# Opening the score banks ahead of K, V's projection behind the scores, and early normalisation in a fused Perceiver block

## The chip, the cores and the metric

The kernel runs on one core of one Trainium2 chip. The metric is the device time of one launch in microseconds (us). The kernel before took 88.11 us (median of three runs, 88.07 to 88.12).

## The reference

Two batches of 64 tokens with 1024 features pass through three stages, each with a layer norm ahead of it and a residual around it. The change touches the second.

```python
x = x + fake_quant(layernorm(x)) @ fake_quant(ctx_4096)           # [2,64,1024] x [2,1024,1024]
x = x + attention(layernorm(x), Wq, Wk, Wv, Wo)                   # 32 query heads, 8 key heads of width 32
x = x + ffn(layernorm(x), int8 weights, scales, bias, LoRA)

# attention
q, k, v = x @ Wq.T, x @ Wk.T, x @ Wv.T                            # Wq 1024x1024, Wk and Wv 256x1024
q, k = rope(q), rope(k)
scores = where(causal, q @ k.T / sqrt(32), min)                   # each key head serves 4 query heads
attn = softmax(scores)
out = (attn @ v) @ Wo.T
```

## The kernel before, in words

The program is written out by hand: each engine has one list of instructions, and semaphores say what an instruction waits for. An engine works through its list in order, so an instruction that waits holds up everything behind it. There is no scheduler.

The 2 x 64 tokens fill the 128 partitions. SyncE issues all large loads in one queue: the context, then the weights of K (`wk`), half 0 of the queries' weights (`wq[0]`, `wq[1]`), V's (`wv`), half 1 of the queries' weights (`wq[2]`, `wq[3]`), then those of the output (`wo`) and the feed-forward stage.

The attention is done in two halves, `a` = 0 and 1, of 16 query heads and 4 key heads each. PE's list runs, after the first stage and the transposes of the normalised tokens: K for both halves (`project` into bank `KP`, 8 steps of 256 columns), the queries of half 0 (`queries(0, ...)`, 8 steps of 512 columns into `QP`), the transposes of K, V (`project` into `VP`, 8 steps of 256 columns), the transposes of the rotated queries (`transpose_queries(0)`), the scores, and so on. A step in float32 shows in the trace as two matmul records, so 8 steps read as x16. DVE rotates K and the queries (`rotate`, lines 599 to 612) when their projections are done; the transposes wait for that.

The scores of a half lie in four PSUM banks, `SCO`. `open_scores(r)` writes the causal mask into bank `r` with one matmul (line 800), and the 32 matmuls of `scores(a)` add to it (line 822). DVE then takes the row maxima and subtracts them (`shift`, lines 630 and 632, two banks at a time), ACT takes the exponentials (line 389), PE transposes these (`transpose_exp`, line 833), ACT copies the transposes back (`take_pT`, line 394), and `attend(a)` multiplies them by V (line 846).

The exponentials are not normalised before that. DVE sums them (line 638), inverts the sums (641) and spreads the inverses (644); PE transposes these (`transpose_inverse`, line 854), ACT copies them (398), and DVE multiplies the result of `attend` by them (`normalise`, line 651), which gives `cT`, the operand of the output projection (`output`, line 869). The projection of half 1's queries (`queries(1, k0, k1)`, line 795) is cut into pieces that stand between these steps in PE's list and occupy PE while DVE and ACT work. In spare time ACT and DVE also sum the rows of the output weights (`sum_wo`, `row_sum`), for the mean of the next norm.

`keep_warm(n, spare)` issues n matmuls whose result nobody reads.

Of the kernel before, what the change touches and what calls it, by code (L numbers as in the profile page):

```python
# [13 lines left out]
P = 128  # L14
B, T, E = 2, 64, 1024
KT = E // P
HALF = 512
# [11 lines left out]
UNITS = B * KT  # L29


WARM_A, WARM_B, WARM_0, WARM_1 = 9, 3, 2, 4

F32 = mybir.dt.float32
F32R = mybir.dt.float32r
# [32 lines left out]
def build(nc, x, ctx_in, ctx_last, params, consts, wk_in, wv_in, wq_in, wo_in, qwT, aT, bT, bias, scales, out):  # L68
    with ExitStack() as es:
        def sb(name, shape, dt):  # L70
            return es.enter_context(nc.sbuf_tensor(name, shape, dt))

        def sem(name):
            return es.enter_context(nc.semaphore(name))
# [48 lines left out]
        rmax = sb("rmax", [P, A, R, G], F32)  # L123
        rsum = sb("rsum", [P, A, R, G], F32)
        rinv = sb("rinv", [P, A, R, G], F32)
        ripS = x0r[:, :].rearrange("p (a i t) -> p a i t", a=A, i=G)
        rinvX = sb("rinvX", [P, A, HALF], F32)
        lora = sb("lora", [P, P], F32R)
        bTs = sb("bTs", [P, E], F32)
        aTs = sb("aTs", [P, KT, LORA_R], F32)  # L130
# [33 lines left out]

        XT = [None, [bank[0], bank[6], bank[1]], [bank[2], bank[3], bank[4]]]
        XP = [bank[2], bank[3]]
        QP, KP, VP = bank[7], bank[5], bank[6]
        KTP, QTP = bank[0], [bank[1], bank[7]]
        SCO = [bank[2], bank[3], bank[4], bank[5]]
        score_pairs = [banks[:, (2 + 2 * j) * HALF:(4 + 2 * j) * HALF].rearrange("p (r n) -> p r n", r=2)  # L170
                       for j in range(2)]
        PTP = [bank[2], bank[4]]
        CTP, RIP = [[bank[0], bank[1]], [bank[3], bank[5]]], [bank[6], bank[7]]
        WOP = [bank[0], bank[1], bank[6]]
        FFP = [bank[5], bank[7], bank[1]]
        LDP = bank[0]
# [60 lines left out]
        s_pT = sem("pT_ready")  # L237
        s_c = sem("attention_done")
        s_sum = sem("rowsum_ready")
        s_inv = sem("rinv_ready")  # L240
        s_rX = sem("rinvX_ready")
        s_rt = sem("rinv_transposed")
# [82 lines left out]
        def _(act):  # L325
# [57 lines left out]
            def take_queries(a):  # L383
                act.wait_ge(s_qt, a + 1)
                nc.scalar.activation(qT[:, 4 * a:4 * a + 4, :], QTP[a][:, :], ACT.Copy).then_inc(s_qT, 1)

            def exponent(a, j):
                act.wait_ge(s_sub, 2 * a + j + 1)
                nc.scalar.activation(eS[:, a, 2 * j:2 * j + 2], sS[:, a, 2 * j:2 * j + 2], ACT.Exp,
                                     scale=float(DH) ** -0.5).then_inc(s_exp, 1)  # L390
# [2 lines left out]
                act.wait_ge(s_pt, 2 * a + j + 1)  # L393
                nc.scalar.activation(pT[:, a, 2 * j:2 * j + 2], PTP[j][:, :], ACT.Copy).then_inc(s_pT, 1)

            def take_inverse(a):
                act.wait_ge(s_rt, a + 1)
                nc.scalar.activation(ripS[:, a], RIP[a][:, :], ACT.Copy).then_inc(s_rip, 1)

            def sum_wo(k):  # L400
                act.wait_ge(s_wo[k // 2], 16)
                if k >= 3:
                    act.wait_ge(s_ws, k - 2)
                nc.scalar.activation(unused[k % 2], wo[:, k, :], ACT.Copy,
                                     accum_out=wo_sum[:, k:k + 1]).then_inc(s_ws, 1)

            take_queries(0)
            act.wait_ge(s_v, 1)
            act.wait_ge(s_nw, 8)
            for b in range(B):  # L410
                toks = slice(b * T, (b + 1) * T)
                for x in range(2):
                    nc.scalar.activation(v2[x * T:(x + 1) * T, b, :], VP[toks, 0:2 * P], ACT.Copy,
                                         scale=rs[toks, 1, 4:5]).then_inc(s_v2, 1)
            sum_wo(0)
            exponent(0, 0)
            exponent(0, 1)
            take_pT(0, 0)
            take_pT(0, 1)
            take_inverse(0)  # L420
            for k in (2, 3, 4):
                sum_wo(k)
            take_queries(1)
            sum_wo(5)
            exponent(1, 0)
            exponent(1, 1)
            take_pT(1, 0)
            take_pT(1, 1)
            take_inverse(1)
# [43 lines left out]
        def _(dve):  # L473
# [144 lines left out]
            rotate(1, QP[:, :], qr[:, 0:HALF], rot[:, 0:HALF], 16)  # L618

            def row_sum(k):  # L620

# [13 lines left out]
            def inverse_sums(a):  # L635
                for j in range(2):
                    dve.wait_ge(s_exp, 2 * a + j + 1)
                    nc.vector.tensor_reduce(rsum[:, a, 2 * j:2 * j + 2], eS[:, a, 2 * j:2 * j + 2], AX.X,
                                            ALU.add).then_inc(s_sum, 1)
                dve.wait_ge(s_sum, 2 * a + 2)  # L640
                nc.vector.reciprocal(rinv[:, a], rsum[:, a]).then_inc(s_inv, 1)
                dve.wait_ge(s_inv, a + 1)
                by_head = rinv[:, a].rearrange("p r i -> p i r").unsqueeze(3).to_broadcast([P, G, R, DH])
                nc.vector.tensor_copy(rinvX[:, a, :].rearrange("p (i r d) -> p i r d", i=G, d=DH),
                                      by_head).then_inc(s_rX, 1)

            def normalise(a):
                dve.wait_ge(s_c, a + 1)
                dve.wait_ge(s_rip, a + 1)
                for x in range(2):  # L650
                    nc.vector.tensor_tensor(cT[:, 4 * a + x:4 * a + 4:2, :],
                                            CTP[a][x][:, 0:2 * P].rearrange("p (m t) -> p m t", m=2),
                                            ripS[:, a, x:G:2, :], ALU.mult).then_inc(s_cT, 1)

            shift(0, 0)
            shift(0, 1)
            inverse_sums(0)
            row_sum(1)
            normalise(0)
            dve.wait_ge(s_q, 2)  # L660
            rotate(2, QP[:, :], qr[:, HALF:E], rot[:, HALF:E], 16)
            row_sum(6)
            row_sum(7)
            shift(1, 0)
            shift(1, 1)
            inverse_sums(1)
            normalise(1)
# [64 lines left out]
        def _(pe):  # L732
# [60 lines left out]
            def project(dst, weight, k0, k1):  # L793
                for k in range(k0, k1):
                    last = nc.tensor.matmul(dst, nT[:, k, :], weight(k), start=(k == 0), stop=(k == KT - 1))  # L795
                return last

            def open_scores(r):

                nc.tensor.matmul(SCO[r][:, 0:2 * P], identb[:, :], maskb[:, :, :].rearrange("p i t -> p (i t)"),  # L800
                                 start=True, stop=False, skip_group_check=True)


            def queries(a, k0, k1):

                return project(QP[:, :], lambda k: wq[:, a, k, :], k0, k1)

            def transpose_queries(a):

# [16 lines left out]

            def transpose_exp(a, j):

                pe.wait_ge(s_exp, 2 * a + j + 1)
                for r in range(2):  # L830
                    for m in range(2):
                        block = eS[:, a, 2 * j + r, 2 * m:2 * m + 2].rearrange("p x t -> p (x t)")
                        last = nc.tensor.transpose(PTP[j][:, (2 * r + m) * P:(2 * r + m + 1) * P], block, ident)  # L833
                last.then_inc(s_pt, 1)
# [15 lines left out]
            def transpose_inverse(a):  # L850

                pe.wait_ge(s_rX, a + 1)
                for i in range(G):
                    last = nc.tensor.transpose(RIP[a][:, i * P:(i + 1) * P], rinvX[:, a, i * P:(i + 1) * P], ident)  # L854
                last.then_inc(s_rt, 1)

            def output(a, j, k0, k1):

                at0, n = WO_PIECES[j]
                row0 = WO_PAD + at0  # L860
                if j == 0:
                    pe.wait_ge(s_wsv, 1 + 2 * a)
                    pe.wait_ge(s_ws, 3 + 2 * a)
# [18 lines left out]


            pe.wait_ge(s_mb, 1)
            for h in range(2):
                pe.wait_ge(s_x1, 1 + h)
                open_scores(h)
            transpose_centred()

            pe.wait_ge(s_wk, 16)  # L890
# [10 lines left out]
            for a in range(A):  # L901
                last = nc.tensor.transpose(KTP[:, a * P:(a + 1) * P], kr[:, a * P:(a + 1) * P], ident)
            last.then_inc(s_kt, 1)
            pe.wait_ge(s_wv, 16)
            project(VP[:, 0:2 * P], lambda k: wv[:, k, :], 0, KT).then_inc(s_v, 1)

            pe.wait_ge(s_rk, 2)
            transpose_queries(0)
            pe.wait_ge(s_wq[2], 16)
            queries(1, 0, 1)  # L910
            for r in (2, 3):
                open_scores(r)
            pe.wait_ge(s_kT, 1)
            pe.wait_ge(s_qT, 1)
            scores(0)
            queries(1, 1, 4)
            transpose_exp(0, 0)
            pe.wait_ge(s_wq[3], 16)
            queries(1, 4, 5)
            transpose_exp(0, 1)  # L920
            queries(1, 5, 6)
            transpose_inverse(0)
            pe.wait_ge(s_v2, 2 * B)
            attend(0)
            queries(1, 6, KT).then_inc(s_q, 1)

            pe.wait_ge(s_cT, 2)
            for c in range(2):
# [13 lines left out]
            output(0, 2, 3, 4)  # L942
            transpose_exp(1, 1)
            output(0, 0, 0, 2)
            transpose_inverse(1)
            attend(1)
            output(0, 0, 2, 4)
            for c in (2, 3):
# [110 lines left out]
```

## Time and profile before

| | us |
|---|---|
| median of three runs | 88.11 |
| the profiled execution | 87.89 |
| its span from first to last instruction | 86.1 |
| outside the span | 1.8 |
| PE busy | 72.9 (85%) |
| DVE busy | 54.1 (63%) |
| ACT busy | 32.1 (37%) |
| POOL busy | 23.1 (27%) |

The profile is of one execution on the chip. PE's matmuls are pipelined: one starts while the last columns of the one before are still on their way, so the recorded durations overlap, and the cost of a matmul in a row of its like is the distance from start to start. PEld is the load of the stationary operand, which goes on beside the matmuls. "Idle before" is the time for which an engine did nothing ahead of an instruction, with the work that ended it. The clock column is TensorE's granted clock; 1.00 is the full 2.4 GHz.

### The profile page before, as it was taken

The page shows a single profiled execution, that of the slowest core. Times are in us where ns is not written, and L with a number is a line of the kernel's source. Part 1 is how long each engine was busy: PE and PEld are TensorE (multiplying, and loading weights), DVE is VectorE, ACT ScalarE, POOL GpSimd, SP SyncE. Part 2 cuts the span into 40 slices and gives each one's busy share as a digit, 9 for nine tenths or more (in the row PEclk, how much of TensorE's full clock was granted, in tenths as well). Part 3 has the DMA queues.
Part 4 walks back from the last instruction along what each step waited for, and adds up shares of the span by engine and source line. Part 5 has one row for each costly group of instructions (what it writes and reads, how often), then busy time and mean ns, then how long its engine had stood idle before and what let it go on. Part 6 is the DMA issues. An engine that isn't in the chain of part 4 may idle for free.

```text
span 86.1 us, 1357 instructions
## 1 busy us (share of the span) xinstructions
PE 72.9 (85%) x534; PEld 43.7 (51%) x535; DVE 54.1 (63%) x113; ACT 32.1 (37%) x56; POOL 23.1 (27%) x17
## 2 busy tenths in 40 slices
PE   0019659977799999999999999999899999999950
PEld 0003135332253885446866555466478648786840
DVE  4488999997467456005306994898953428658670
ACT  2400360000671980001069649752649703460000
POOL 7990039900000006990000000079910000000000
PEclk9999999999999999999999999999999999999999
DMA  3899999999999999999999999920000000000122
GB/s 30 313 395 423 434 426 423 426 423 411 411 423 426 375 436 426 407 423 407 415 421 409 417 383 358 401 101 11 0 0 0 8 0 0 0 0 0 61 81 102
DMA packets 5878, 22.83 MB, mean 265 GB/s; under 512 B 624, under 2 KB 2288, under 8 KB 4208
## 3 DMA queue, kind: packets, MB, share of 16 engines
q1 hardware_dynamic: 5584, 22.68, 66.0%
q10 hardware_dynamic: 288, 0.07, 0.4%
q8 instruction: 4, 0.07, 0.3%
q14 instruction: 2, 0.02, 0.1%
HBM read 22.22 MB, written 0.52 MB: 264 GB/s over the span
## 4 chain that ended last, share of the span: by engine, by line
PE 63%; DMA 21%; DVE 6%; SPq 4%; ACT 2%; issue 1%; ACTq 0%
PE bank L795 25%; DMA raw<-ctx_dram 21%; PE bank L869 13%; PE bank L963 9%; PE bank L761 3%; SPq L294 3%; PE bank L822 2%; PE bank L833 2%; DVE ctxq L632 2%; DVE rmax L630 2%; ACT ctxq L362 1%; PE bank L846 1%; PE bank L789 1%; PE bank L811 1%; PE bank L854 1%
## 5 line engine op out<-in xcount | busy, mean ns | idle before, releaser
L869 PE MATMUL bank<-raw,turned 128*128 128x512 f32 (+2 forms) x48 | 15.3, 455 | 0.0
L795 PE MATMUL bank<-wq,nT 128*128 128x512 f32 x32 | 14.9, 599 | 0.0
L560 DVE TENSOR_SCALAR ctxq<-raw,sc,par 128x1024 uint8<-128x1024 f32 (+1 forms) x15 | 12.3, 870 | 2.7 <-DMA raw<-ctx_dram 1.4
L761 PE MATMUL bank<-ctxq,shift_parts 128*64 128x512 f16 x64 | 9.8, 384 | 2.0 <-DVE ctxq L560 1.2
L736 PE MATMUL bank<-warmb 128*128 128x512 bf16 x17 | 6.2, 510 | 6.2 <-DVE stats L526 6.0
L869 PEld LDWEIGHTS bank<-raw,turned 128*128 128x128 f32 x48 | 8.6, 190 | 4.6 <-issue 4.0
L795 PEld LDWEIGHTS bank<-wq,nT 128*128 128x128 f32 x32 | 5.7, 190 | 5.1 <-issue 4.7
L453 POOL TENSOR_SCALAR x0r<-xs,rowsum 128x1024 f32<-128x1024 f32 x1 | 5.1, 5132 | 5.6 <-DVE rowsum L573 5.6
L761 PEld LDWEIGHTS bank<-ctxq,shift_parts 128*64 128x64 f16 x64 | 3.1, 109 | 7.0 <-DVE ctxq L560 4.2
L362 ACT ACTIVATE ctxq<-raw,par,sc 128x512 uint8<-128x512 f32 (+1 forms) x3 | 2.9, 960 | 9.8 <-DMA raw<-ctx_dram 9.3
L736 PEld LDWEIGHTS bank<-warmb 128*128 128x128 bf16 x18 | 1.8, 118 | 9.1 <-issue 8.8
L761 PE MATMUL bank<-ctxq,q1T 128*64 128x512 f16 x32 | 6.2, 379 | 0.0
L469 POOL CAST qwa<-raw 128x2048 fp32r<-128x2048 int8 x3 | 5.6, 1897 | 0.0
L630 DVE TENSOR_REDUCE rmax<-bank 128x8 f32<-128x512 f32 x4 | 2.7, 686 | 4.5 <-PE bank L822 4.5
L605 DVE TENSOR_TENSOR ctxq<-bank,rot_tab 128x512 f32<-128x512 f32 x2 | 1.4, 692 | 6.5 <-PE bank L795 6.5
L285 POOL MEMSET ctxq<- 128x2048 f32 x3 | 5.3, 1807 | 0.0
L455 POOL CAST bF<-bTs 128x1024 fp32r<-128x1024 f32 x1 | 1.0, 1039 | 15.7 <-DMA bTs<-bT_dram 15.7
L963 PE MATMUL bank<-qwa,n_hi 128*128 128x288 f32 (+2 forms) x24 | 5.2, 333 | 0.0
L463 POOL CAST qwa<-aTs 128x128 fp32r<-128x128 f32 x1 | 0.3, 296 | 17.5 <-issue 17.5
L459 POOL TENSOR_TENSOR bF<-bTs,bF 32x1024 fp32r<-32x1024 f32 x2 | 4.7, 2372 | 0.2
L963 PE MATMUL bank<-qwa,n_lo 128*128 128x288 f32 (+2 forms) x24 | 4.6, 326 | 0.0
L963 PEld LDWEIGHTS bank<-qwa,n_hi 128*128 128x128 f32 x24 | 3.7, 191 | 0.5 <-issue 0.3
(116 smaller groups left out, 116.2 us busy)
## 6 DMA issues: line engine op xcount, KB each, us to landing
raw<-ctx_dram SPq DMA_DIRECT2D x7, 1024.0 KB, 12.1
wq<-wq_dram SPq DMA_DIRECT2D x4, 1024.0 KB, 22.3
raw<-wo_dram SPq DMA_DIRECT2D x4, 1024.0 KB, 22.2
raw<-ctx_last_dram SPq DMA_DIRECT2D x2, 512.0 KB, 19.1
wk<-wk_dram SPq DMA_DIRECT2D x1, 1024.0 KB, 21.2
wv<-wv_dram SPq DMA_DIRECT2D x1, 1024.0 KB, 21.1
raw<-qwT_dram SPq DMA_DIRECT2D x1, 1024.0 KB, 21.5
xs<-x_dram SPq DMA_DIRECT2D x1, 512.0 KB, 3.9
```

The source lines that it names most:

```text
L285: engine.memset(words, HALF_FILL).then_inc(s_fill[c], 1)
L362: nc.scalar.activation(ctx_bytes[:, u * E:(u + 1) * E, 0][:, cols], ctx_words(1, k, cols), ACT.Identity, scale=sc[:, 1:2], bias=par[:, Z2: ...
L453: nc.gpsimd.tensor_scalar(x0r[:, :], xs[:, :], rowsum[:, 1:2], 0.0, ALU.add, ALU.add).then_inc(s_x0r, 1)
L459: nc.gpsimd.tensor_tensor(bF[rows, :], bTs[rows, :], bF[rows, :], ALU.subtract).then_inc(s_bF, 1)
L469: nc.gpsimd.tensor_copy(*wide(piece)).then_inc(s_qwf, 1)
L560: nc.vector.tensor_scalar(to[:, cols], ctx_words(b, k, cols), sc[:, 1:2], par[:, Z2:Z2 + 1], ALU.mult, ALU.add).then_inc(s_u8, 1)
L630: nc.vector.tensor_reduce(top, s4, AX.X, ALU.max).then_inc(s_max, 1)
L736: nc.tensor.matmul(spare[:, 0:HALF], warmb[:, 0:P], warmb[:, :], start=True, stop=True)
L761: last = nc.tensor.matmul(XP[j][toks, 0:c1 - c0], lhsT(toks), ctxq[:, at0 + c0:at0 + c1], start=(k == 0 and n == 0), stop=(k == KT - 1 and ...
L795: last = nc.tensor.matmul(dst, nT[:, k, :], weight(k), start=(k == 0), stop=(k == KT - 1))
L869: last = nc.tensor.matmul(WOP[j][:, 0:n], cT[:, k, :], wo_row[:, k, row0:row0 + n], start=(k == 0), stop=(k == KT - 1))
L963: last = nc.tensor.matmul(FFP[j][:, 0:width], src[:, k, :], qwa[:, k, first:first + width], start=(n == 0 and k == 0), stop=(n == 1 and k ...
```

## The change

All four score banks of half 0 are opened in one place, ahead of the transposes of the normalised tokens, in place of two there and two behind V; one `keep_warm` matmul goes. V's projection moves from ahead of the query transposes to behind the scores, and the first three steps of half 1's queries take its old place. For half 0 the exponentials are normalised by DVE (two at a time: sum, inverse, multiply in place) and only then transposed, so that `transpose_inverse(0)`, its copy and the spreading go, and `cT` is a plain copy that ACT makes. Half 1 works as before. The banks are dealt out anew: each half of the queries has its own (6 and 7), K is in 7, V in 1. ACT's and DVE's sums of output weights change places a little. No load is issued at another place.

```diff
-WARM_A, WARM_B, WARM_0, WARM_1 = 9, 3, 2, 4
+WARM_A, WARM_B, WARM_0, WARM_1 = 9, 3, 2, 3
-        QP, KP, VP = bank[7], bank[5], bank[6]
-        KTP, QTP = bank[0], [bank[1], bank[7]]
+        QP, KP, VP = [bank[6], bank[7]], bank[7], bank[1]
+        KTP, QTP = bank[0], [bank[6], bank[7]]
@@ ACT
+            def take_attention():
+                act.wait_ge(s_c, 1)
+                for x in range(2):
+                    nc.scalar.activation(cT[:, x:4:2, :], CTP[0][x][:, 0:2 * P].rearrange("p (m t) -> p m t", m=2),
+                                         ACT.Copy).then_inc(s_cT, 1)
             take_queries(0)
+            exponent(0, 0)
+            exponent(0, 1)
             act.wait_ge(s_v, 1)
...
-            sum_wo(0)
-            exponent(0, 0)
-            exponent(0, 1)
             take_pT(0, 0)
             take_pT(0, 1)
-            take_inverse(0)
-            for k in (2, 3, 4):
-                sum_wo(k)
+            take_attention()
+            sum_wo(0, 3)
+            sum_wo(1, 4)
             take_queries(1)
-            sum_wo(5)
+            sum_wo(2, 0)
+            sum_wo(3, 5)
@@ DVE
+            def probabilities(j):
+                sums(0, j)
+                dve.wait_ge(s_sum, j + 1)
+                nc.vector.reciprocal(rinv[:, 0, 2 * j:2 * j + 2], rsum[:, 0, 2 * j:2 * j + 2]).then_inc(s_inv, 1)
+                dve.wait_ge(s_inv, j + 1)
+                e4 = eS[:, 0, 2 * j:2 * j + 2]
+                nc.vector.tensor_tensor(e4, e4, rinv[:, 0, 2 * j:2 * j + 2].unsqueeze(3).to_broadcast([P, 2, G, T]),
+                                        ALU.mult).then_inc(s_p, 1)
             shift(0, 0)
             shift(0, 1)
-            inverse_sums(0)
+            probabilities(0)
+            probabilities(1)
             row_sum(1)
-            normalise(0)
+            row_sum(2)
             dve.wait_ge(s_q, 2)
@@ PE
             def transpose_exp(a, j):
-                pe.wait_ge(s_exp, 2 * a + j + 1)
+                if a == 0:
+                    pe.wait_ge(s_p, j + 1)
+                else:
+                    pe.wait_ge(s_exp, 2 * a + j + 1)
...
-            for h in range(2):
-                pe.wait_ge(s_x1, 1 + h)
-                open_scores(h)
+            for r in (2, 3, 0, 1):
+                if r < 2:
+                    pe.wait_ge(s_x1, 1 + r)
+                open_scores(r)
             transpose_centred()
...
-            pe.wait_ge(s_wv, 16)
-            project(VP[:, 0:2 * P], lambda k: wv[:, k, :], 0, KT).then_inc(s_v, 1)
-
+            pe.wait_ge(s_wq[2], 16)
+            queries(1, 0, 3)
             pe.wait_ge(s_rk, 2)
             transpose_queries(0)
-            pe.wait_ge(s_wq[2], 16)
-            queries(1, 0, 1)
-            for r in (2, 3):
-                open_scores(r)
+            queries(1, 3, 4)
             pe.wait_ge(s_kT, 1)
             pe.wait_ge(s_qT, 1)
             scores(0)
-            queries(1, 1, 4)
-            transpose_exp(0, 0)
+            pe.wait_ge(s_wv, 16)
+            project(VP[:, 0:2 * P], lambda k: wv[:, k, :], 0, KT).then_inc(s_v, 1)
             pe.wait_ge(s_wq[3], 16)
             queries(1, 4, 5)
+            transpose_exp(0, 0)
+            queries(1, 5, 6)
             transpose_exp(0, 1)
-            queries(1, 5, 6)
-            transpose_inverse(0)
+            queries(1, 6, 7)
             pe.wait_ge(s_v2, 2 * B)
             attend(0)
-            queries(1, 6, KT).then_inc(s_q, 1)
+            queries(1, 7, KT).then_inc(s_q, 1)
```

PE's list from the transposes of K (line 902) on, before; `wv` is V's step, `wq` a step of half 1's queries, `cst,ctxq` at line 811 the query transposes and at 833 those of the exponentials, 822 the scores, 854 the transposes of the inverses:

```order
L902 MATMUL bank<-cst,kr 128x128 x2
L795 MATMUL bank<-wv,nT 128x256 x8
L811 MATMUL bank<-cst,ctxq 128x128 x4
L795 MATMUL bank<-wq,nT 128x512
L800 MATMUL bank<-maskb,identb 128x256 x2
L822 MATMUL bank<-kT,turned 64x64 x32
L795 MATMUL bank<-wq,nT 128x512 x3
L833 MATMUL bank<-cst,ctxq 128x128 x4
L795 MATMUL bank<-wq,nT 128x512
L833 MATMUL bank<-cst,ctxq 128x128 x4
L795 MATMUL bank<-wq,nT 128x512
L854 MATMUL bank<-cst,rinvX 128x128 x4
```

The same place in the changed kernel, where every line number is some 22 to 26 higher (928 is the transposes of K, 833 those of the queries, 844 the scores, 858 the transposes of the exponentials, 871 `attend`):

```order
L928 MATMUL bank<-cst,kr 128x128 x2
L817 MATMUL bank<-wq,nT 128x512 x3
L833 MATMUL bank<-cst,ctxq 128x128 x4
L817 MATMUL bank<-wq,nT 128x512
L844 MATMUL bank<-kT,turned 64x64 x32
L817 MATMUL bank<-wv,nT 128x256 x8
L817 MATMUL bank<-wq,nT 128x512
L858 MATMUL bank<-cst,ctxq 128x128 x4
L817 MATMUL bank<-wq,nT 128x512
L858 MATMUL bank<-cst,ctxq 128x128 x4
L817 MATMUL bank<-wq,nT 128x512
L871 MATMUL bank<-ctxq,v 32x2x64 x16
```

Three query steps stand where V stood, V stands behind the scores, the two openings (800) and the transposes of the inverses (854) are gone from this stretch.

DVE's list from the first maxima of half 0 (line 630) on, before; 638 is the sums, 641 the inverses, 644 their spreading, 651 the product with the result of `attend`:

```order
L630 TENSOR_REDUCE rmax<-bank 128x8
L632 TENSOR_TENSOR ctxq<-bank,rmax 128x512
L630 TENSOR_REDUCE rmax<-bank 128x8
L632 TENSOR_TENSOR ctxq<-bank,rmax 128x512
L638 TENSOR_REDUCE rsum<-ctxq 128x8 x2
L641 RECIPROCAL rinv<-rsum 128x16
L644 COPY rinvX<-rinv 128x512
L623 TENSOR_REDUCE raw<-raw 128x1
L651 TENSOR_TENSOR turned<-bank,x0r 128x2x128 x2
```

The same place after; 645 is the sums of two banks, 652 their inverses, 655 the multiplication of the exponentials in place:

```order
L637 TENSOR_REDUCE rmax<-bank 128x8
L639 TENSOR_TENSOR ctxq<-bank,rmax 128x512
L637 TENSOR_REDUCE rmax<-bank 128x8
L639 TENSOR_TENSOR ctxq<-bank,rmax 128x512
L645 TENSOR_REDUCE rsum<-ctxq 128x8
L652 RECIPROCAL rinv<-rsum 128x8
L655 TENSOR_TENSOR ctxq<-ctxq,rinv 128x512
L645 TENSOR_REDUCE rsum<-ctxq 128x8
L652 RECIPROCAL rinv<-rsum 128x8
```

The sums are split by pairs of banks, and each pair's multiplication stands ahead of the next pair's sum; the spreading and the product behind `attend` are gone from half 0.

## Rows read from the trace of the kernel before

**Rows 1.** the page: busy share, 40 slices of clock and DMA
```profile
PE 72.9 (85%) x534; PEld 43.7 (51%) x535; DVE 54.1 (63%) x113; ACT 32.1 (37%) x56; POOL 23.1 (27%) x17
...
PEclk9999999999999999999999999999999999999999
DMA  3899999999999999999999999920000000000122
```

**Rows 2.** chain that ended last (start us, us, what), 52 to 57 us
```profile
52.23 1.91 PE bank L795 x4
54.14 2.15 PE bank L869 x6
...
56.32 0.66 PE bank L811 x4
```

**Rows 3.** timeline of PE, 36 to 57 us (start us, us, engine line op)
```profile
35.62 4.03 PE L795 MATMUL bank<-wq,nT 128*128 128x512 f32 x9
...
39.70 3.62 PE L795 MATMUL bank<-wv,nT 128*128 128x256 f32 x16
43.16 0.60 PE L811 MATMUL bank<-cst,ctxq 128*128 128x128 f32 x4
...
44.45 0.38 PE L800 MATMUL bank<-maskb,identb 128*128 128x256 bf16 x2
44.77 1.06 PE L822 MATMUL bank<-kT,turned 32*64 32x64 f32 x64
45.76 2.84 PE L795 MATMUL bank<-wq,nT 128*128 128x512 f32 x6
48.44 0.60 PE L833 MATMUL bank<-cst,ctxq 128*128 128x128 f32 x4
...
51.03 0.60 PE L854 MATMUL bank<-cst,rinvX 128*128 128x128 f32 x4
51.56 0.67 PE L846 MATMUL bank<-ctxq,v 64*32 64x128 f32 x32
52.16 1.98 PE L795 MATMUL bank<-wq,nT 128*128 128x512 f32 x4
```

**Rows 4.** timeline of SyncE's queue, issue of the third quarter of the query weights
```profile
17.14 4.09 SPq L304 DMA_DIRECT2D wq<-wq_dram  x1
```

**Rows 5.** DMA issues at 17.1 to 17.3 us (KB each, us to landing)
```profile
wq<-wq_dram SPq DMA_DIRECT2D x1, 1024.0 KB, 23.2
```

**Rows 6.** timeline of DVE, 39 to 57 us
```profile
41.07 0.69 DVE L612 TENSOR_TENSOR ctxq<-ctxq 128x512 f32<-128x512 f32 x1
45.87 0.69 DVE L630 TENSOR_REDUCE rmax<-bank 128x8 f32<-128x512 f32 x1 [4.10 <-PE bank L822]
46.59 0.69 DVE L632 TENSOR_TENSOR ctxq<-bank,rmax 128x512 f32<-128x512 f32 x1
...
48.52 1.47 DVE L638 TENSOR_REDUCE rsum<-ctxq 128x8 f32<-128x512 f32 x2
...
54.18 0.69 DVE L605 TENSOR_TENSOR ctxq<-bank,rot_tab 128x512 f32<-128x512 f32 x1 [1.06 <-PE bank L795]
...
55.57 0.69 DVE L612 TENSOR_TENSOR ctxq<-ctxq 128x512 f32<-128x512 f32 x1
```

**Rows 7.** timeline of ACT, 43 to 47 us
```profile
43.79 0.60 ACT L385 ACTIVATE turned<-bank 128x512 f32<-128x512 f32 x1 [3.51 <-PE bank L811]
44.29 1.94 ACT L413 ACTIVATE v<-bank,rs 64x256 f32<-64x256 f32 x4
```

**Rows 8.** groups by line and form, DVE (xcount, busy us, mean ns, idle before)
```profile
L641 DVE RECIPROCAL rinv<-rsum 128x16 f32<-128x16 f32 x2 | 0.5, 254 | 0.1
...
L533 DVE RECIPROCAL sc<-par 128x2 f32<-128x2 f32 x1 | 0.2, 155 | 0.0
```

**Rows 9.** two stretches: length, busy us of PE, PEld, DVE, ACT, POOL, then PEclk
```profile
39.70:54.00 14.30, 14.30 (x149) 9.12 (x148) 8.55 (x15) 8.59 (x16) 0.00 (x0) 1.00 1.03 398
84.00:85.50 1.50, 0.00 (x0) 0.00 (x0) 0.00 (x0) 0.00 (x0) 0.00 (x0) 1.00 0.38 131
```

More of the change, by code:

```diff
@@ L125, in build @@
         rinv = sb("rinv", [P, A, R, G], F32)
-        ripS = x0r[:, :].rearrange("p (a i t) -> p a i t", a=A, i=G)
-        rinvX = sb("rinvX", [P, A, HALF], F32)
+        ripS = x0r[:, 0:HALF].rearrange("p (i t) -> p i t", i=G)
+        rinvX = sb("rinvX", [P, HALF], F32)
         lora = sb("lora", [P, P], F32R)
@@ L172, in build @@
         PTP = [bank[2], bank[4]]
-        CTP, RIP = [[bank[0], bank[1]], [bank[3], bank[5]]], [bank[6], bank[7]]
+        CTP, RIP = [[bank[0], bank[1]], [bank[3], bank[5]]], bank[7]
         WOP = [bank[0], bank[1], bank[6]]
@@ L239, in build @@
         s_sum = sem("rowsum_ready")
+        s_p = sem("first_half_normalised")
         s_inv = sem("rinv_ready")
@@ L394, in take_pT, with take_inverse, sum_wo @@
                 nc.scalar.activation(pT[:, a, 2 * j:2 * j + 2], PTP[j][:, :], ACT.Copy).then_inc(s_pT, 1)
[L396 to L400, printed above, removed]
+            def take_inverse():
+                act.wait_ge(s_rt, 1)
+                nc.scalar.activation(ripS[:, :, :], RIP[:, :], ACT.Copy).then_inc(s_rip, 1)
+            def take_attention():
[3 more added lines that the diff above has]
+                                         ACT.Copy).then_inc(s_cT, 1)
+            def sum_wo(n, k):
                 act.wait_ge(s_wo[k // 2], 16)
-                if k >= 3:
-                    act.wait_ge(s_ws, k - 2)
-                nc.scalar.activation(unused[k % 2], wo[:, k, :], ACT.Copy,
+                if n >= 2:
+                    act.wait_ge(s_ws, n - 1)
+                nc.scalar.activation(unused[n % 2], wo[:, k, :], ACT.Copy,
                                      accum_out=wo_sum[:, k:k + 1]).then_inc(s_ws, 1)
             take_queries(0)
+            exponent(0, 0)
+            exponent(0, 1)
             act.wait_ge(s_v, 1)
@@ L428, in _ @@
             take_pT(1, 1)
-            take_inverse(1)
+            take_inverse()
             nc.scalar.activation(warm[:, :], warm[:, :], ACT.Sqrt).then_inc(s_warm, 1)
@@ L617, in _ @@
             dve.wait_ge(s_q, 1)
-            rotate(1, QP[:, :], qr[:, 0:HALF], rot[:, 0:HALF], 16)
+            rotate(1, QP[0][:, :], qr[:, 0:HALF], rot[:, 0:HALF], 16)
             def row_sum(k):
@@ L633, in shift, with sums @@
                                         ALU.subtract).then_inc(s_sub, 1)
-            def inverse_sums(a):
-                for j in range(2):
[L637 to L644, printed above, removed]
+            def sums(a, j):
+                dve.wait_ge(s_exp, 2 * a + j + 1)
+                nc.vector.tensor_reduce(rsum[:, a, 2 * j:2 * j + 2], eS[:, a, 2 * j:2 * j + 2], AX.X,
+                                        ALU.add).then_inc(s_sum, 1)
@@ new lines, in probabilities, with inverse_sums @@
+            def probabilities(j):
[6 more added lines that the diff above has]
+                                        ALU.mult).then_inc(s_p, 1)
+            def inverse_sums():
+                for j in range(2):
+                    sums(1, j)
+                dve.wait_ge(s_sum, 4)
+                nc.vector.reciprocal(rinv[:, 1], rsum[:, 1]).then_inc(s_inv, 1)
+                dve.wait_ge(s_inv, 3)
+                by_head = rinv[:, 1].rearrange("p r i -> p i r").unsqueeze(3).to_broadcast([P, G, R, DH])
+                nc.vector.tensor_copy(rinvX[:, :].rearrange("p (i r d) -> p i r d", i=G, d=DH),
@@ L645, in inverse_sums, with normalise @@
                                       by_head).then_inc(s_rX, 1)
-            def normalise(a):
-                dve.wait_ge(s_c, a + 1)
-                dve.wait_ge(s_rip, a + 1)
+            def normalise():
+                dve.wait_ge(s_c, 2)
+                dve.wait_ge(s_rip, 1)
                 for x in range(2):
-                    nc.vector.tensor_tensor(cT[:, 4 * a + x:4 * a + 4:2, :],
-                                            CTP[a][x][:, 0:2 * P].rearrange("p (m t) -> p m t", m=2),
-                                            ripS[:, a, x:G:2, :], ALU.mult).then_inc(s_cT, 1)
+                    nc.vector.tensor_tensor(cT[:, 4 + x:KT:2, :],
+                                            CTP[1][x][:, 0:2 * P].rearrange("p (m t) -> p m t", m=2),
+                                            ripS[:, x:G:2, :], ALU.mult).then_inc(s_cT, 1)
@@ L655, in _ @@
             shift(0, 0)
             shift(0, 1)
-            inverse_sums(0)
+            probabilities(0)
+            probabilities(1)
             row_sum(1)
-            normalise(0)
+            row_sum(2)
             dve.wait_ge(s_q, 2)
-            rotate(2, QP[:, :], qr[:, HALF:E], rot[:, HALF:E], 16)
+            rotate(2, QP[1][:, :], qr[:, HALF:E], rot[:, HALF:E], 16)
             row_sum(6)
@@ L665, in _ @@
             shift(1, 1)
-            inverse_sums(1)
-            normalise(1)
+            inverse_sums()
+            normalise()
             dve.wait_ge(s_o, 1)
@@ L804, in queries @@
             def queries(a, k0, k1):
-                return project(QP[:, :], lambda k: wq[:, a, k, :], k0, k1)
+                return project(QP[a][:, :], lambda k: wq[:, a, k, :], k0, k1)
             def transpose_queries(a):
@@ L848, in attend, with transpose_inverse @@
                 last.then_inc(s_c, 1)
-            def transpose_inverse(a):
-                pe.wait_ge(s_rX, a + 1)
+            def transpose_inverse():
+                pe.wait_ge(s_rX, 1)
                 for i in range(G):
-                    last = nc.tensor.transpose(RIP[a][:, i * P:(i + 1) * P], rinvX[:, a, i * P:(i + 1) * P], ident)
+                    last = nc.tensor.transpose(RIP[:, i * P:(i + 1) * P], rinvX[:, i * P:(i + 1) * P], ident)
                 last.then_inc(s_rt, 1)
@@ L861, in output @@
                 if j == 0:
-                    pe.wait_ge(s_wsv, 1 + 2 * a)
-                    pe.wait_ge(s_ws, 3 + 2 * a)
+                    pe.wait_ge(s_wsv, 2 + 2 * a)
+                    pe.wait_ge(s_ws, 3 + a)
                     row0, n = row0 - 1, n + 1
@@ L944, in _ @@
             output(0, 0, 0, 2)
-            transpose_inverse(1)
+            transpose_inverse()
             attend(1)
```

## The prediction

> **What bounds the kernel now.** I read the page first: PE is busy for 85% of the span, more than any other engine, at a granted clock of 1.00, its upper level of 2.4 GHz, in every slice [rows 1]. The change touches the stretch from the transposes of K to those of half 1's queries, so the next view is that of stretches: from 39.70 to 54.00 us PE is busy for all 14.30 us [rows 9]. The timeline of PE gives the cost of each step there, from start to start [rows 3], and the chain of waits shows where it ends: the last query steps, three output steps (2.15 us), and then the query transposes of half 1 at 56.32 us [rows 2]. DVE's rotation of those queries starts at 54.18, when the last query step is done, and ends at 55.57 + 0.69 = 56.26 [rows 6]; the transposes follow 0.06 later. So the number to forecast is the shift of the start of this rotation. What stands behind 56.3 us is the same list with the same waits, and I carry the shift to the end unchanged. ACT's and DVE's sums of output weights, which move, have room there, as checked below.
>
> The sum is made in the profiled execution (87.89 us, of which 86.1 are span). The median of the runs is 88.11, 0.22 more; I add the shift to that.
>
> **Prices.** Nine query matmuls and the two transposes of K (0.11 each) fill 35.62 to 39.70, so a query matmul costs (4.08 - 0.22) / 9 = 0.43 us, and a step, which has two, 0.86; the result of the last is there about 0.59 after its start (the six from 45.76 end at 48.60, five distances and the late start of 0.10 below behind the first). V's projection costs 43.16 - 39.70 = 3.46, the scores 45.76 - 44.77 = 0.99, four transposes 0.43, `attend` 0.60 [rows 3]. The first query matmul after the scores costs 0.10 more: six took 2.68 from start to start (45.76 to 48.44) where 6 x 0.43 is 2.57. The change of matmul shape into scores and `attend` costs 0.10 each: two openings take 0.22 of the 0.32 from 44.45 to 44.77. Four transposes that had to wait took 0.66 in place of 0.60 [rows 2, 3]: 0.06 extra. A released engine starts about 0.05 after the end it waited for (56.26 to 56.32).
>
> **What is removed.** Two openings, 0.22 us, leave PE's stretch. They go ahead of the norm transposes, where PE has a warm matmul less and waits for the norm anyway; I price that at nothing, and with the cover gone it would be the same 0.22. The four transposes of the inverses, 51.56 - 51.03 = 0.53 less the 0.10 that `attend` pays anyway, give 0.43. Removed: 0.65 us. If no wait came in, that would be the gain.
>
> **The first wait: the third quarter of the query weights.** Before, V's steps stood at 39.70, and its weights were long there. Now three query steps stand there, and they need `wq[2]`. It is issued at 17.14 us and lands 23.2 later, at 40.3 [rows 4, 5], and the queue is full all that time [rows 1]. PE would be ready at 39.70, so it waits until 40.35, and its first matmul pays 0.10. Everything behind PE's wait waits too: the query transposes, the scores, and with them DVE and ACT. Three steps then end at 40.35 + 0.10 + 2.57 = 43.02. DVE has finished half 0's rotation at 41.07 + 0.69 = 41.76 [rows 6], so the transposes start at 43.02, against 43.16. V used to cover that rotation with 3.46 us; the new cover, the wait included, is 3.32. The query step behind them ends at 43.02 + 0.43 + 0.86 = 44.31. ACT's copy of the transposes starts 0.63 after their start and takes 0.60 [rows 3, 7], to 44.25, so it doesn't delay the scores, which start at 44.41, against 44.77: 0.36 earlier, not the 1.1 that the list alone would give.
>
> Here the Trainium skill has a rule: TensorE: Matmul & The Clock Gate, Part 3, The mechanism, says that PE pulls weight loads ahead of matmuls in flight. By it the load of the stationary operand, long at hand, would be over when the data lands, and the sum would be 0.10 lower. The row speaks against it: the six matmuls at 45.76 show the 0.10 at the first one [rows 3]. I keep 0.10.
>
> **The second and third wait: normalised exponentials.** DVE starts 1.10 after the scores do (45.87 against 44.77), at 45.51, and its first sum 2.65 after that (48.52 - 45.87), at 48.16 [rows 6]. One pair of banks then needs a sum (1.47 / 2 = 0.73), an inverse of 8 columns and a multiplication of 512. The inverse lies between 0.155 (2 columns) and 0.254 (16) [rows 8]; I take 0.20 and 0.03 to start. The multiplication isn't in the trace; the nearest rows are a 512-column sum of two SBUF operands, 0.69, and the subtraction of a broadcast, 0.69 [rows 6]. Its bounds are 0.61, the distance to the next start where nothing is waited for (maxima and subtractions of two pairs fill 2.65 us, so one pair 1.33, of which the wait of 46.59 - 45.87 = 0.72 leaves 0.61), and the sum's 0.73; I take 0.69 and 0.03. First pair done: 48.16 + 0.73 + 0.23 + 0.72 = 49.84, PE may go at 49.89. PE gets there at 44.41 + 0.99 + 0.10 + 3.46 + 0.86 = 49.82: a tie, with 0.07 lost and 0.06 for the late start. V thus hides the longer DVE work for the first pair, and a gain at the first wait would move both.
>
> PE then has 0.49 of transposes and 0.86 of a query step, to 51.24. DVE's second sum starts while the multiplication drains, 0.08 ahead of its end, at 49.76, and its pair is done 1.68 later, at 51.44; PE goes at 51.49 and loses 0.25. With both unknowns at their bounds this moves by 0.2 either way, since two inverses and two multiplications stand in a row. Transposes and a query step end at 51.49 + 0.49 + 0.86 = 52.84. ACT's copy of the second transposes is done at 51.49 + 0.06 + 0.63 + 0.60 = 52.78, so `attend` starts at 52.94. The four copies of V, 1.94 us [rows 7], now stand on ACT between the exponentials and the first of these copies: V ends at about 49.1, they at 51.1, the first copy at 51.7, 0.5 ahead of the second one's data. They cost nothing unless ACT is 0.4 later.
>
> `attend` ends at 53.54, the last query step's second matmul starts at 54.07 and ends at 54.66, and DVE rotates from 54.70: **0.52 later than 54.18**, where 0.65 less work would have been 0.65 earlier. With PE released a little sooner at two of the four places (each start is known to 0.05) it is 0.35; I take 0.45.
>
> **What lies beside.** `cT` is now two copies of 256 columns on ACT. The nearest row is V's copies, 0.49 each [rows 7]: from 53.7 to 54.7, when PE is ready at 54.5. Three output steps of 2.15 us would then start at most 0.25 late and end at 56.9, while the rotation allows the transposes at 56.84: no cost, or 0.06. DVE's two row sums (1.2 each) run from 51.4 to 53.8 and are over when the rotation starts. SyncE's list is the same.
>
> So: removed 0.65; added 0.75 at the first wait, 0.13 at the second, 0.31 at the third, less some 0.1 for starts that I counted late. Forecast 88.11 + 0.45 = **88.56 us** (88.34 for a profiled execution), own range 88.3 to 88.8.
>
> **The rivals.**
> - *The weights are there in time.* If `wq[2]` landed by 39.70, the 0.75 would be gone, the query transposes would start at 42.27, still behind the rotation, the scores 1.1 earlier than before, and each later time moves 0.75 with them: 88.56 - 0.75 = 87.81. It decides from a landing of 39.9 on, which gives no change. For it: only 0.6 us are lacking after 23 of transfer. Against it: the queue is full and its order the same, and PE's own time hangs on the same queue. Chance 0.12.
> - *No change*: the third wait vanishes (multiplications at 0.61, inverses at 0.16: 0.2), and PE's restart after the landing costs nothing (0.10): 88.56 - 0.3 = 88.26, or a little less with the landing 0.1 earlier. Chance 0.17.
> - *The change does less than it says*: DVE's longer work isn't hidden behind V, because ACT's copies of V or a multiplication above 0.73 come in the way: 0.3 more, 88.85. Chance 0.07.
> - *The clock falls during the wait*: from the upper to the lower level six query matmuls would cost 2.57 us more, so 91 or above. PE's granted clock is still 1.00 in 1.50 us without any matmul at the end [rows 9], more than twice the new wait. Chance 0.02. [...]
>
> **How the numbers follow.** The forecast's case has 0.62. Slower by over 0.2% (about what a measurement of this kernel can tell from no change, 0.18 us) are it, the third and the fourth rival: 0.71. Within 0.2% is the second, 0.17; faster the first, 0.12. The range 88.0 to 88.95 holds all but the lower part of the first rival, the fourth, and a little of the third.
>
> **What would show it.** In the profile after: PE idle ahead of the first query step behind K, ended by the DMA of `wq`, for 0.65 us; scores at about 44.4; V unbroken behind them; transposes of the second pair of exponentials waiting about 0.25 for a DVE multiplication; the rotation of half 1's queries at 54.6. The forecast is wrong if that first idle time is below 0.3, or if the rotation starts ahead of 54.18.

## The result, and the profile after

The changed kernel takes 88.37 us (median of 6 runs, 88.34 to 88.47) against 88.08 for the kernel before (6 runs, 87.92 to 88.12). The ratio is 1.0043, with a 95% interval of 1.0033 to 1.0054: slower by 0.29 to 0.48 us. Forecast were +0.45 and 88.56, range 88.0 to 88.95 (the sum's own 88.3 to 88.8).

The profiled execution took 88.35 us, its span is 86.6. The timeline of PE over the changed stretch (columns as in [rows 3]; 928 is K's transposes, 817 a projection, 833 the query transposes, 844 the scores, 858 the transposes of the exponentials, 871 `attend`):

```profile
39.71 0.38 PE L928 MATMUL bank<-cst,kr 128*128 128x128 f32 x2
40.36 2.84 PE L817 MATMUL bank<-wq,nT 128*128 128x512 f32 x6 [0.28 <-DMA wq<-wq_dram]
43.04 0.60 PE L833 MATMUL bank<-cst,ctxq 128*128 128x128 f32 x4
43.48 1.02 PE L817 MATMUL bank<-wq,nT 128*128 128x512 f32 x2
44.43 1.06 PE L844 MATMUL bank<-kT,turned 32*64 32x64 f32 x64
45.43 3.72 PE L817 MATMUL bank<-wv,nT 128*128 128x256 f32 x16
...
49.89 0.66 PE L858 MATMUL bank<-cst,ctxq 128*128 128x128 f32 x4
50.38 1.02 PE L817 MATMUL bank<-wq,nT 128*128 128x512 f32 x2
51.45 0.66 PE L858 MATMUL bank<-cst,ctxq 128*128 128x128 f32 x4
51.94 1.02 PE L817 MATMUL bank<-wq,nT 128*128 128x512 f32 x2
52.90 0.67 PE L871 MATMUL bank<-ctxq,v 64*32 64x128 f32 x32
...
56.79 0.66 PE L833 MATMUL bank<-cst,ctxq 128*128 128x128 f32 x4
```

Read it from start to start. PE is done with K's transposes at 39.71 + 0.22 = 39.93 and starts the first query step at 40.36, released by a DMA. The idle time shown, 0.28, is less than these 0.43, because the end of the matmul before is recorded with its latency. The transposes of the exponentials last 0.66 and not 0.60 each, the mark of a start that waited. The loads of the stationary operands name the releaser:

```profile
40.36 0.30 PEld L817 LDWEIGHTS bank<-wq,nT 128*128 128x128 f32 x2 [0.51 <-DMA wq<-wq_dram]
...
49.89 0.42 PEld L858 LDWEIGHTS bank<-cst,ctxq 128*128 128x128 f32 x4 [0.71 <-DVE ctxq L655]
...
51.45 0.42 PEld L858 LDWEIGHTS bank<-cst,ctxq 128*128 128x128 f32 x4 [0.87 <-DVE ctxq L655]
```

L655 is the multiplication that normalises. The same on DVE, with the second half's rotation in the last line ([rows 6] has it at 54.18):

```profile
48.19 0.68 DVE L645 TENSOR_REDUCE rsum<-ctxq 128x8 f32<-128x512 f32 x1
48.90 0.20 DVE L652 RECIPROCAL rinv<-rsum 128x8 f32<-128x8 f32 x1
49.14 0.69 DVE L655 TENSOR_TENSOR ctxq<-ctxq,rinv 128x512 f32<-128x512 f32 x1
...
50.70 0.69 DVE L655 TENSOR_TENSOR ctxq<-ctxq,rinv 128x512 f32<-128x512 f32 x1
...
54.66 0.69 DVE L612 TENSOR_TENSOR ctxq<-bank,rot_tab 128x512 f32<-128x512 f32 x1 [1.01 <-PE bank L817]
```

And the chain that ended last now runs back into the load, not into the context and the first stage:

```profile
17.36 22.96 DMA wq<-wq_dram
...
40.36 2.84 PE bank L817 x6
```

The issue at 17.36 plus 22.96 is a landing at 40.32, where [rows 4, 5] gave 40.3.

### The profile page after: what moved, and what is told of

Same layout as the page of the kernel before. It is cut to its first block, busy times and chain, and to the rows that moved or that the text cites. A ratio compares the mean times of both kernels' runs of the same rounds, so it can differ in the third digit from the quotient of the medians.

```text
span 86.6 us, 1345 instructions
## 1 busy us (share of the span) xinstructions
PE 74.3 (86%) x530; PEld 43.9 (51%) x530; DVE 55.4 (64%) x114; ACT 31.3 (36%) x55; POOL 23.3 (27%) x17
## 4 chain that ended last, share of the span: by engine, by line
PE 46%; DMA 27%; SPq 18%; DVE 4%; issue 1%; ACT 1%
DMA wq<-wq_dram 27%; PE bank L894 13%; PE bank L817 13%; PE bank L986 9%; SPq L305 5%; SPq L295 4%; SPq L307 2%; SPq L308 2%; PE bank L844 2%; SPq L300 2%; PE bank L858 2%; DVE ctxq L639 2%; DVE rmax L637 2%; PE bank L871 1%; PE bank L833 1%
## 5 line engine op out<-in xcount | busy, mean ns | idle before, releaser
L758 PE MATMUL bank<-warmb 128*128 128x512 bf16 x17 | 6.9, 557 | 5.8 <-DVE stats L533 5.8
L630 DVE TENSOR_REDUCE raw<-raw 128x1 f32<-128x1024 f32 x4 | 4.7, 1210 | 0.0
```

Of the source, the lines that this page charges most:

```text
L630: nc.vector.tensor_reduce(wo_sum[:, k:k + 1], wo[:, k, :], AX.X, ALU.add).then_inc(s_wsv, 1)
L758: nc.tensor.matmul(spare[:, 0:HALF], warmb[:, 0:P], warmb[:, :], start=True, stop=True)
```

## The experiments

Of each run the table gives the median, the ratio to the kernel before (which ran beside it, 87.98 to 88.08), and, from the profile, the distance from the start of K's transposes to the start of half 1's query transposes, worked out from two lines of PE's timeline. Where PE waits for no load, this distance is free of what happens in the first stage. In the changed kernel and in runs 5 and 6 a landing stands in it, so there it also gets shorter when K ends later.

| run | median us | ratio, 95% interval | stretch us | against before |
|---|---|---|---|---|
| before | 88.08 | 1 | 16.84 | 0 |
| changed | 88.37 | 1.0043 (1.0033 to 1.0054) | 17.08 | +0.24 |
| 1, V's weights later | 87.70 | 0.9963 (0.9950 to 0.9976) | 16.55 | -0.29 |
| 2, V ahead again | 88.59 | 1.0066 (1.0054 to 1.0078) | 17.43 | +0.59 |
| 3, openings alone | 87.81 | 0.9977 (0.9968 to 0.9986) | 16.62 | -0.22 |
| 4, no early normalisation | 87.83 | 0.9980 (0.9971 to 0.9988) | 16.62 | -0.22 |
| 5, before, V's weights later | 88.67 | 1.0078 (1.0063 to 1.0093) | 17.51 | +0.67 |
| 6, a longer wait | 92.21 | none | 21.18 | +4.34 |
| 7, waits filled | 87.38 | 0.9933 (0.9919 to 0.9948) | 16.20 | -0.64 |

The last column and the change of the median agree within 0.1 us in all but run 6: what happens in this stretch is what happens to the time.

**1. V's weights later.** The changed kernel, one load moved in SyncE's list:

```diff
-                if c == 1:
+                if c == 2:
                     sp.dma_start(wv[:, :, :], wv_in).then_inc(s_wv, 16)
```

> The changed kernel with one load moved: V's weights are issued behind the third quarter of the query weights instead of ahead of it, so that quarter lands 2.5 us earlier, at 37.8. Theory A (the wait for that quarter costs the time): PE's idle time ahead of the first query step behind K goes, with the late first matmul 0.53 us in the profile of after; the query transposes then start at K's end + 2.57 and all behind them moves by that: 87.84 +- 0.1, faster than both kernels. Theory B (the early normalisation is what costs): the wait only covers time that is lost again at the normalised exponentials; 88.3. Theory C (V behind the scores is what costs): 88.3 too.

87.70: faster than both kernels, as theory A has it, and not the 88.3 of theories B and C. It is 0.14 below the 87.84 expected, just outside the 0.1 given with it; 0.09 of that is the kernel before, which took 87.99 beside this run and 88.08 beside the changed kernel. PE's timeline of this run:

```profile
39.69 0.38 PE L928 MATMUL bank<-cst,kr 128*128 128x128 f32 x2
39.91 2.74 PE L817 MATMUL bank<-wq,nT 128*128 128x512 f32 x6
42.49 0.60 PE L833 MATMUL bank<-cst,ctxq 128*128 128x128 f32 x4
...
49.33 0.66 PE L858 MATMUL bank<-cst,ctxq 128*128 128x128 f32 x4
...
50.89 0.66 PE L858 MATMUL bank<-cst,ctxq 128*128 128x128 f32 x4
```

And its first load of a stationary operand for the six matmuls:

```profile
39.80 0.30 PEld L817 LDWEIGHTS bank<-wq,nT 128*128 128x128 f32 x2
```

The six matmuls follow K's transposes at once and take 2.74 in place of 2.84, and each later step is 0.55 or 0.56 earlier than after. So the wait for the load alone turned a gain into a loss.

**2. V ahead again.** The changed kernel with V back in its old place, on PE and in ACT's copies:

```diff
@@ ACT
             take_queries(0)
-            exponent(0, 0)
-            exponent(0, 1)
             act.wait_ge(s_v, 1)
...
+            exponent(0, 0)
+            exponent(0, 1)
             take_pT(0, 0)
@@ PE
-            pe.wait_ge(s_wq[2], 16)
-            queries(1, 0, 3)
+            pe.wait_ge(s_wv, 16)
+            project(VP[:, 0:2 * P], lambda k: wv[:, k, :], 0, KT).then_inc(s_v, 1)
             pe.wait_ge(s_rk, 2)
             transpose_queries(0)
-            queries(1, 3, 4)
+            pe.wait_ge(s_wq[2], 16)
+            queries(1, 0, 1)
...
             scores(0)
-            pe.wait_ge(s_wv, 16)
-            project(VP[:, 0:2 * P], lambda k: wv[:, k, :], 0, KT).then_inc(s_v, 1)
+            queries(1, 1, 4)
             pe.wait_ge(s_wq[3], 16)
             queries(1, 4, 5)
```

> The changed kernel with V's projection back ahead of the query transposes, its copies on ACT back ahead of the exponentials, and the query steps as before (one ahead of the scores, four behind them); early openings and early normalisation stay. No wait for the third quarter is left, but nothing long stands behind the scores. Theory A (also this order loses, at another place): scores at K's end + 4.8, the first normalised pair 5.5 behind them, so PE, which has 4.5 us of work there, waits about 1 us: 88.7 (0.3 over after). Theory C (V behind the scores is what costs): 88.0 or below, the gain of the removed 0.65.

88.59, theory A's 88.7 against theory C's 88.0. PE waits for the first normalised pair:

```profile
45.70 3.70 PE L817 MATMUL bank<-wq,nT 128*128 128x512 f32 x8
50.16 0.66 PE L858 MATMUL bank<-cst,ctxq 128*128 128x128 f32 x4 [0.76 <-DVE ctxq L655]
```

The eight query matmuls would have let it go on at 45.70 + 3.53 = 49.23; it starts at 50.16. Run 3 below has V in this place and the early openings, but normalises as before, and takes 87.81, 0.78 less. So early normalisation needs V, or other work as long, behind the scores; theory C falls.

**3. Openings alone.** The kernel before with all four banks opened ahead of K, the new banks and one warm matmul less:

```diff
-            for h in range(2):
-                pe.wait_ge(s_x1, 1 + h)
-                open_scores(h)
+            for r in (2, 3, 0, 1):
+                if r < 2:
+                    pe.wait_ge(s_x1, 1 + r)
+                open_scores(r)
...
-            for r in (2, 3):
-                open_scores(r)
             pe.wait_ge(s_kT, 1)
```

> The kernel before with the early openings of all four banks alone (with the banks of the changed kernel and its three warm matmuls); V and the normalisation as before. Theory A: 0.22 us leave PE's stretch and nothing comes for it: 87.86. Rival: the openings were covered by the wait for ACT's copy of the query transposes (its copy ends 0.38 ahead of the scores), or the banks cost something: 88.08.

87.81, 0.18 below its neighbour's 87.99, and 0.22 in the profile: the priced 0.22. They cost nothing where they went: K's transposes start at 39.66, as in run 5, which opens the banks as before.

**4. No early normalisation.** As run 1, with `inverse_sums(0)`, `transpose_inverse(0)`, `take_inverse(0)` and `normalise(0)` of before; of the edit against run 1 only the line of PE's list is shown:

```diff
             queries(1, 6, 7)
+            transpose_inverse(0)
             pe.wait_ge(s_v2, 2 * B)
             attend(0)
```

> As the run with V's weights later, but without the early normalisation: exponentials transposed as they are, inverses transposed and copied, the product behind attend on DVE, as before. Theory A (the early normalisation is a wash: 0.43 of transposes removed, 0.44 of waits added): within 0.1 of the run with V's weights later, 87.9. Theory B (it is what costs): 0.2 or more below that run, 87.6.

87.83, and the stretch is 0.07 longer than in run 1; the intervals of the two runs overlap. Theory A's wash, or a gain of early normalisation near 0.1 (0.13 by the medians); not theory B's loss.

```profile
49.22 0.60 PE L834 MATMUL bank<-cst,ctxq 128*128 128x128 f32 x4
...
50.52 0.60 PE L834 MATMUL bank<-cst,ctxq 128*128 128x128 f32 x4
...
51.82 0.60 PE L855 MATMUL bank<-cst,rinvX 128*128 128x128 f32 x4
52.35 0.67 PE L847 MATMUL bank<-ctxq,v 64*32 64x128 f32 x32
```

The transposes of the exponentials (834 here) last 0.60: nothing waits. Those of the inverses (855) are paid instead, 0.53 up to `attend`, less the 0.10 that `attend` pays anyway. `attend` starts at 52.35, and at 52.34 in run 1.

**5. Before, V's weights later.** The load order of run 1 in the kernel before, where V stands first in PE's list:

```diff
-                if c == 1:
+                if c == 2:
                     sp.dma_start(wv[:, :, :], wv_in).then_inc(s_wv, 16)
```

> The kernel before with only the load of V's weights moved behind the third quarter of the query weights, the edit that made the changed kernel faster. Theory A (what costs is that PE's list asks for a load before its place in the queue): here V stands first in PE's list and its weights now land at 40.3, so V waits as the query step did in the changed kernel: idle of 0.43 and 0.10 at the first matmul, 88.5. Rival (the order of these two loads is good or bad by itself): faster than before, 87.7.

```profile
39.66 0.38 PE L902 MATMUL bank<-cst,kr 128*128 128x128 f32 x2
40.46 3.72 PE L795 MATMUL bank<-wv,nT 128*128 128x256 f32 x16 [0.42 <-DMA wv<-wv_dram]
```

88.67: the same edit that gave 0.6 to one kernel takes 0.7 from the other. That is 0.17 over the 88.5 expected, since the wait was longer than the 0.43 carried over from the changed kernel: from K's end at 39.66 + 0.22 to 40.46 it is 0.58, and with the 0.10 at the first matmul 0.68. Neither order is good by itself; PE's list and the queue have to agree.

**6. A longer wait.** The changed kernel, the third and fourth quarter exchanged in the queue:

```diff
-            for c in range(4):
+            for c in (0, 1, 3, 2):
                 h, kk = divmod(c, 2)
```

> The changed kernel with the last two quarters of the query weights issued in the other order, so that the third lands 2.5 us later, at 42.8. Theory A (the landing sets all that follows): the same shift at every step behind it, 88.37 + 2.48 = 90.85. Rival (part of the wait is cover for DVE's and ACT's work, which then no longer waits): 90.3 or less.

One execution took 90.78, at a mean granted clock of 0.998: the forecast 90.85, to 0.07. Three took 92.17 to 92.43, at 0.979 or 0.980. The profile is of one of these (92.25). Three lines of PE's timeline, then five stretches (length, busy us of PE, PEld, DVE, ACT, POOL, then PEclk, the DMA share and GB/s):

```profile
42.87 4.27 PE L817 MATMUL bank<-wq,nT 128*128 128x512 f32 x6 [2.94 <-DMA wq<-wq_dram]
46.98 0.60 PE L833 MATMUL bank<-cst,ctxq 128*128 128x128 f32 x4
...
60.73 0.66 PE L833 MATMUL bank<-cst,ctxq 128*128 128x128 f32 x4
```

```profile
38.00:39.90 1.90, 1.90 (x6) 0.68 (x5) 0.15 (x1) 0.00 (x0) 0.91 (x1) 1.00 1.02 423
39.90:42.80 2.90, 0.03 (x1) 0.00 (x0) 1.90 (x4) 0.39 (x1) 0.00 (x0) 0.92 1.00 412
42.80:44.00 1.20, 1.13 (x2) 0.61 (x3) 0.00 (x0) 0.00 (x0) 0.00 (x0) 0.50 1.03 420
44.00:46.00 2.00, 2.00 (x4) 0.85 (x3) 0.00 (x0) 0.00 (x0) 0.00 (x0) 0.56 1.03 412
46.00:48.00 2.00, 2.00 (x9) 0.96 (x7) 0.00 (x0) 0.39 (x1) 0.00 (x0) 1.00 1.02 418
```

PE has nothing for 2.9 us, the clock falls to the lower level (1.2 GHz) towards the end of that, and after the landing it stays there for some 3 us. The fall is seen in this one profile. That the two other executions over 92 had it too is concluded from their times: a low mean clock alone doesn't tell it, since two executions of run 1 had 0.974 and 0.975 and took 87.70 and 87.62. The expectation reckoned without a fall of the clock, so 90.78 is the one to hold against it, and the table gives no ratio. The profile speaks against the rival as well: from the query transposes to those of half 1 it takes 60.73 - 46.98 = 13.75 us, and the changed kernel takes the same 13.75 (43.04 to 56.79). The wait covered nothing that comes later, and theory A stands.

**7. Waits filled.** Run 1 with PE's pieces cut anew, so that the scores come as early as DVE's rotation allows:

```diff
-            queries(1, 0, 3)
+            queries(1, 0, 2)
+            pe.wait_ge(s_wv, 16)
+            project(VP[:, 0:2 * P], lambda k: wv[:, k, :], 0, 1)
             pe.wait_ge(s_rk, 2)
             transpose_queries(0)
-            queries(1, 3, 4)
+            queries(1, 2, 3)
...
-            pe.wait_ge(s_wv, 16)
-            project(VP[:, 0:2 * P], lambda k: wv[:, k, :], 0, KT).then_inc(s_v, 1)
+            project(VP[:, 0:2 * P], lambda k: wv[:, k, :], 1, KT).then_inc(s_v, 1)
+            queries(1, 3, 4)
             pe.wait_ge(s_wq[3], 16)
             queries(1, 4, 5)
```

> The changed kernel with V's weights later, and PE's pieces cut anew: two query steps and one step of V ahead of the query transposes, one query step between them and the scores, seven steps of V and two query steps behind the scores. The scores come 0.4 us earlier (as soon as the rotation allows), so both pairs of normalised exponentials are ready when PE gets to them (at 49.3 and 50.6 against 48.9 and 50.5). Theory A (normalising early saves 0.43, but its two waits gave that back): the waits of 0.04 and 0.25 and their late starts of 0.06 each go, 0.36 below the run with V's weights later: 87.35. Rival (they are not on the path, another wait ends last at attend or at the rotation): 87.7, as in that run.

```profile
43.43 1.06 PE L844 MATMUL bank<-kT,turned 32*64 32x64 f32 x64
...
49.27 0.60 PE L858 MATMUL bank<-cst,ctxq 128*128 128x128 f32 x4
49.71 1.02 PE L817 MATMUL bank<-wq,nT 128*128 128x512 f32 x2
50.57 0.60 PE L858 MATMUL bank<-cst,ctxq 128*128 128x128 f32 x4
...
51.96 0.67 PE L871 MATMUL bank<-ctxq,v 64*32 64x128 f32 x32
...
55.85 0.66 PE L833 MATMUL bank<-cst,ctxq 128*128 128x128 f32 x4
```

87.38, 0.6 below the kernel before: the scores come at 43.43 against 43.88 in run 1, the transposes last 0.60, and from 49.27 to 51.96 PE is never late. Against run 4, which has no such waits either and still transposes the inverses, it is 0.45 lower (0.42 in the stretch): the 0.43 of these transposes.

## Why the prediction was right

| step | before | foretold | after |
|---|---|---|---|
| first query step behind K | | 40.35 | 40.36 |
| query transposes | 43.16 | 43.02 | 43.04 |
| scores | 44.77 | 44.41 | 44.43 |
| first normalised pair to PE | | 49.89 | 49.89 |
| second | | 51.49 | 51.45 |
| `attend` | 51.56 | 52.94 | 52.90 |
| rotation of half 1 | 54.18 | 54.70 | 54.66 |
| query transposes of half 1 | 56.32 | 56.84 | 56.79 |

All starts are in us of the span. From the wait on each step was foretold within 0.05. The rotation moved by 0.48, between the 0.52 of the steps and the 0.45 that I made of it for starts counted late.

- *Removed, 0.65.* Shown in its two parts: the openings by run 3, the transposes of the inverses by runs 4 and 7.
- *The first wait.* Its end was right, its length mis-sized. The wait is a difference of two clocks: the landing, at 40.3 before and 40.32 after, hangs on the queue, while K's end hangs on the context, and the profile of before is of an execution in which that came early. K's transposes started 0.22 ahead of V's 39.70 [rows 3], at 39.48; in the runs here they started at 39.55 to 39.71. DVE's last piece of the context and K's transposes in the kernel before, then DVE's piece in the changed kernel:

```profile
24.79 0.55 DVE L560 TENSOR_SCALAR ctxq<-raw,sc,par 128x512 uint8<-128x512 f32 x1 [0.76 <-DMA raw<-ctx_last_dram]
...
39.48 0.38 PE L902 MATMUL bank<-cst,kr 128*128 128x128 f32 x2
```

```profile
25.02 0.55 DVE L567 TENSOR_SCALAR ctxq<-raw,sc,par 128x512 uint8<-128x512 f32 x1 [0.80 <-DMA raw<-ctx_last_dram]
```

From this piece to K's transposes it is 14.69 in both (39.48 - 24.79 and 39.71 - 25.02). So the wait was 0.43 and not 0.65 in the profile after, and the change of the time +0.29 (medians) or +0.38 (ratio) and not +0.45. By profiled executions alone, 88.35 less 87.89, it is +0.46: the sum holds against its own execution. The step to the median is where it was off: the prediction added the median's 0.22 over the profile to a time that the landing now sets, which K no longer moves as long as it ends ahead of the landing. That K ended later in the other executions of the kernel before is concluded, since they have no profile; run 5, which is that kernel but for the place of one load, has K's transposes at 39.66. Runs 1 and 5, which move only a landing, show that the time is lost in this wait. The range held the result, but one sign is half missed: the forecast was to be wrong with less than 0.3 of idle time there. The view prints 0.28; from start to start, as the 0.65 was reckoned, it is 0.43.

- *The 0.10 of the first matmul.* Six matmuls took 2.84 after the wait and 2.74 without it (run 1), as priced. That is luck in part: the row it was taken from stands behind the scores, where nothing waited. The Trainium skill says that PE pulls weight loads ahead of matmuls in flight (TensorE: Matmul & The Clock Gate, Part 3, The mechanism). Run 1 agrees: the load starts at 39.80, 0.11 ahead of its matmul, while K's transposes are still on their way. In the changed kernel the load itself was held by the wait: it starts at 40.36, released by the DMA. So this row doesn't speak against the page, which is about matmuls in flight and not about a wait; the prediction had set one against the other. A program in which the load stands ahead of the wait was not run.
- *The second and third wait.* Inverse 0.20, multiplication 0.69, as taken; the gain of run 7 over run 1 is 0.32 (0.35 in the stretch) where 0.13 + 0.31 were priced.
- *What lies beside.* ACT's two copies for `cT` took 0.66 together, not 0.97, and cost nothing.
- *The rivals.* The weights in time would have given 87.81; run 1 made that case and gave 87.70. The clock did not fall in the changed kernel: PEclk is 1.00 from 39.9 to 42.8 there. Run 6 shows that this rival was real all the same, with a wait of 2.9 in place of 0.43; it cost 1.43 there and not the 2.57 priced, since the clock was back before the six matmuls were over. *No change* would have needed a third wait of nothing and a free restart: the wait was 0.21 (51.45 against 50.38 + 0.86) and the restart 0.10. Nothing of the third rival is seen: the multiplication took 0.69, and `attend` starts 0.96 behind the last query step (51.94 to 52.90), the step and the change of shape and no wait.

## What to carry to other kernels

When work is moved ahead in an engine's list, look up when its operands land: a load's place in the queue is part of the order, and moving one without the other can cost more than the whole edit saves. A wait that hangs on two clocks, here a landing and the engine's own progress, has no fixed size: take it from several executions, or give it a range. And taking work off the busiest engine pays only once the longer chain that replaces it is covered: early normalisation was a wash until the scores came early enough for DVE to be done in time.

## What the runs showed of the hardware

In the profile of run 6 the granted clock fell within a wait of 2.9 us, and six query matmuls then took 4.11 us from start to start (42.87 to 46.98) where 2.68 is usual: the longer wait cost 2.4 us by itself (90.78 less 88.37) and 1.4 more by the clock. I had counted on the 1.50 us without matmuls at the end of the kernel before [rows 9] as a sign that such gaps are harmless. In that stretch and in the wait of 0.43 the clock did not fall, but the stretch is part of a longer gap: PE's last matmul there ends at 81.89 + 1.10 = 82.99, and just behind the stretch the clock column of the same profile is down to 0.70:

```profile
85.70:86.10 0.40, 0.00 (x0) 0.00 (x0) 0.00 (x0) 0.00 (x0) 0.00 (x0) 0.70 0.00 0
```

The Trainium skill warns that a long idle gap of PE in the middle of a kernel brings the lower clock back (TensorE: Matmul & The Clock Gate, Why this matters for your kernels). The trace of run 6 agrees, with 0.50 (1.2 GHz) in the clock column after the gap.
